# Expert layers' normalisation in five groups of tiles, gate logits from resting weights in four column groups

### What does this kernel compute?

```python
def _layernorm(x, axis=-1, eps=1e-05):
    m = jnp.mean(x, axis=axis, keepdims=True)
    v = jnp.var(x, axis=axis, keepdims=True)
    return (x - m) / jnp.sqrt(v + eps)

# layer 0: experts take the best S * 2 scores
logits = xf @ gate_weight.T
scores = jax.nn.softmax(logits, axis=-1).T
...
# layer 1: two experts for each row
scores = jax.nn.softmax(jnp.einsum('td,ed->te', x, gate_w).astype(jnp.float32), axis=-1)
...
h = h + _L0_ffn_ref(_layernorm(h, axis=-1), ...)
...
h = h + _L1_ffn_ref(_layernorm(h, axis=-1), ...)
```

### What was edited?

In `build_norm` the 41 tiles are worked on in five groups (8, 8, 8, 8 and 9 tiles). VectorE's statistics of the next group are put between the small operations of a group, GpSimd's power is taken for each group, and the normalisations of a group come behind it. Identity and gate weights are loaded behind the first group of `h`. In the logits the gate weights rest, padded from 8 to 32 columns, four times side by side in TensorE's columns; 32 rows of each of up to 16 tiles move past each of the four (512 columns), 16 tiles to one PSUM bank. VectorE turns the 32x32 blocks of the result on the way to SBUF, so that logits lie 32 apart for each tile. In layer 0 the turned rows are now kept for all tiles (`xt`), as in layer 1.

```diff
@@ build_norm @@
-        xs = [sb(f"xs{p}", [GF, G, 2 * 128]) for p in range(2)] if xt is None else None
-        p_l = ctx.enter_context(nc.psum_tensor(pre + "p_l", [128, 512], F32))
-        LOAD = 8
+        LOAD = 8
+        BANK = 16
+        groups = [range(a, b) for a, b in zip(range(0, NTILE - LOAD, LOAD),
+                                              [*range(LOAD, NTILE - LOAD, LOAD), NTILE])]
+        banks = [range(a, min(a + BANK, NTILE)) for a in range(0, NTILE, BANK)]
+        wg = sb("wg", [GF, G, 32])
+        p_l = ctx.enter_context(nc.psum_tensor(pre + "p_l", [128, len(banks), 512], F32))
...
@@ sync @@
-            sp.dma_start(wg[:], gate_in).then_inc(loaded, 16)
-            sp.dma_start(ident[:], ident_in).then_inc(loaded, 16)
+            for k, tiles in enumerate(groups):
+                part = slice(tiles[0], tiles[-1] + 1)
+                sp.dma_start(h[:, part, :], h_in.rearrange(order, p=128)[:, part, :]).then_inc(h_loaded[k], 16)
+                if k == 0:
+                    sp.dma_start(ident[:], ident_in).then_inc(loaded, 16)
+                    sp.dma_start(wg[:], gate_in).then_inc(loaded, 16)
@@ gpsimd @@
-            pool.wait_ge(var_ready, 1)
-            nc.gpsimd.tensor_tensor(rstd[:], var[:], half[:], ALU.pow).then_inc(rstd_ready, 1)
+            for k, tiles in enumerate(groups):
+                part = slice(tiles[0], tiles[-1] + 1)
+                pool.wait_ge(var_ready, k + 1)
+                nc.gpsimd.tensor_tensor(rstd[:, part], var[:, part], half[:, part], ALU.pow).then_inc(rstd_ready, 1)
@@ vector @@
+            def stats_of(k, at, n):
+                if k == len(groups):
+                    return
+                if at == 0:
+                    dve.wait_ge(h_loaded[k], 16)
+                for i in groups[k][at:at + n]:
+                    nc.vector.bn_stats(stats[:, i, :], h[:, i, :]).then_inc(stats_ready, 1)
+
+            def deviations(k):
+                part = slice(groups[k][0], groups[k][-1] + 1)
+                m, v = stats[:, part, 1:5:3], stats[:, part, 2:6:3]
+                dve.wait_ge(stats_ready, groups[k][-1] + 1)
+                nc.vector.tensor_tensor(gap[:, part], m[:, :, 0], m[:, :, 1], ALU.subtract).then_inc(parts_ready, 1)
+                nc.vector.tensor_tensor(var[:, part], v[:, :, 0], v[:, :, 1], ALU.add).then_inc(parts_ready, 1)
+                nc.vector.tensor_tensor(mean[:, part], m[:, :, 0], m[:, :, 1], ALU.add).then_inc(parts_ready, 1)
+                stats_of(k + 1, 0, 2)
+                dve.wait_ge(parts_ready, 3 * k + 3)
...
+                stats_of(k + 1, 2, 1)
+                dve.wait_ge(halves_ready, 3 * k + 3)
+                nc.vector.tensor_tensor(var[:, part], var[:, part], sq[:, part], ALU.add).then_inc(var_ready, 1)
+                stats_of(k + 1, 3, len(groups[k]) + 1)
+
+            stats_of(0, 0, LOAD)
+            for k, tiles in enumerate(groups):
+                deviations(k)
+                dve.wait_ge(rstd_ready, k + 1)
+                for i in tiles:
+                    nc.vector.tensor_scalar(t["rows"][:, i, 0:D], h[:, i, :], mean[:, i:i + 1], rstd[:, i:i + 1],
+                                            ALU.subtract, ALU.mult).then_inc(xn_ready, 1)
+            for b, tiles in enumerate(banks):
+                dve.wait_ge(logits_done, b + 1)
+                nc.vector.transpose(turned_logits[:, tiles[0]:tiles[-1] + 1, :].rearrange("p t e -> p (t e)"),
+                                    p_l[:, b, 0:32 * len(tiles)])
@@ tensor @@
-            def gate_logits(n):
-                pe.wait_ge(xt_copied, n + 1)
-                for k, i in enumerate(pairs[n]):
-                    for g in range(G):
-                        mm = nc.tensor.matmul(p_l[:, i * n_gate:(i + 1) * n_gate],
-                                              turned(n)[:, g, k * 128:(k + 1) * 128], wg[:, g, :],
-                                              start=(g == 0), stop=(g == G - 1))
+            def gate_logits(b):
+                tiles = banks[b]
+                pe.wait_ge(xt_copied, tiles[-1] // 2 + 1)
+                by_tile = xt[:, :, 128 * tiles[0]:128 * tiles[-1] + 128].rearrange("p g (i t) -> p g i t", t=128)
+                for g in range(G):
+                    for j in range(4):
+                        mm = nc.tensor.matmul(p_l[32 * j:32 * j + 32, b, 0:32 * len(tiles)], wg[:, g, :],
+                                              by_tile[:, g, :, 32 * j:32 * j + 32], start=(g == 0), stop=(g == G - 1),
+                                              tile_position=(0, 32 * j), skip_group_check=True)
                 mm.then_inc(logits_done, 1)
-            turn(0)
-            for n in range(len(pairs)):
-                if n + 1 < len(pairs):
-                    turn(n + 1)
-                gate_logits(n)
+            for n, pair in enumerate(pairs):
+                turn(n)
+                if pair[0] % BANK == 2 and n > 1:
+                    gate_logits(pair[0] // BANK - 1)
+            gate_logits(len(banks) - 1)
@@ build_moe0, build_moe1 @@
-  logits=sb("logits", [128, NTILE, n_gate])
+  turned_logits=sb("turned_logits", [128, NTILE, 32]), xt=sb("xt", [GF, G, S])
+  t["logits"] = t["turned_logits"][:, :, 0:E0]
@@ layout @@
-    c["f0_gate_w"] = by_groups(x["L0_ffn_gate_weight"].T)
+    c["f0_gate_w"] = by_groups(np.pad(x["L0_ffn_gate_weight"].T, ((0, 0), (0, 24))))
```

More of the change, by code:

```diff
@@ L1109, in build_norm @@
 @stage
-def build_norm(nc, pre, h_in, ident_in, gate_in, t, n_gate, order, more):
+def build_norm(nc, pre, h_in, ident_in, gate_in, t, order, more):
     with ExitStack() as ctx:
@@ L1117, in sem @@
             return nc.alloc_semaphore(name=pre + name)
-        h, xt, logits, ident = t["h"], t.get("xt"), t["logits"], t["ident"]
-        wg = sb("wg", [GF, G, n_gate])
+        LOAD = 8
+        BANK = 16
+        h, xt, turned_logits, ident = t["h"], t["xt"], t["turned_logits"], t["ident"]
+        groups = [range(a, b) for a, b in zip(range(0, NTILE - LOAD, LOAD),
+                                              [*range(LOAD, NTILE - LOAD, LOAD), NTILE])]
+        banks = [range(a, min(a + BANK, NTILE)) for a in range(0, NTILE, BANK)]
+        pairs = [range(i, min(i + 2, NTILE)) for i in range(0, NTILE, 2)]
+        wg = sb("wg", [GF, G, 32])
         stats = sb("stats", [128, NTILE, 6])
@@ L1127, in build_norm @@
         rstd = sb("rstd", [128, NTILE])
-        xs = [sb(f"xs{p}", [GF, G, 2 * 128]) for p in range(2)] if xt is None else None
         p_x = ctx.enter_context(nc.psum_tensor(pre + "p_x", [128, 2, 512], F32))
-        p_l = ctx.enter_context(nc.psum_tensor(pre + "p_l", [128, 512], F32))
-        LOAD = 8
+        p_l = ctx.enter_context(nc.psum_tensor(pre + "p_l", [128, len(banks), 512], F32))
         loaded = sem("loaded")
         more_in = sem("more_in")
-        h_loaded = [sem(f"h_loaded{k}") for k in range(NTILE // LOAD + 1)]
+        h_loaded = [sem(f"h_loaded{k}") for k in range(len(groups))]
         half_ready = sem("half_ready")
         stats_ready = sem("stats_ready")
-        vec = sem("vec")
+        parts_ready = sem("parts_ready")
+        halves_ready = sem("halves_ready")
         var_ready = sem("var_ready")
@@ L1144, in build_norm @@
         logits_done = sem("logits_done")
-        pairs = [range(i, min(i + 2, NTILE)) for i in range(0, NTILE, 2)]
         block = ctx.enter_context(nc.Block())
-        def turned(n):
-            w = 128 * len(pairs[n])
-            return xt[:, :, 256 * n:256 * n + w] if xt is not None else xs[n % 2][:, :, 0:w]
         @block.sync
         def _(sp):
[L1155 to L1158, removed]
-            sp.dma_start(wg[:], gate_in).then_inc(loaded, 16)
-            sp.dma_start(ident[:], ident_in).then_inc(loaded, 16)
+            for k, tiles in enumerate(groups):
[4 more added lines that the diff above has]
+                    sp.dma_start(wg[:], gate_in).then_inc(loaded, 16)
             for dst, src in more:
@@ L1195, in _ @@
-            dve.wait_ge(logits_done, len(pairs))
-            nc.vector.tensor_copy(logits[:], p_l[:, 0:NTILE * n_gate].rearrange("p (t e) -> p t e", e=n_gate)
-                                  ).then_inc(vec, 1)
+            def stats_of(k, at, n):
[5 more added lines that the diff above has]
+                    nc.vector.bn_stats(stats[:, i, :], h[:, i, :]).then_inc(stats_ready, 1)
@@ new lines, in deviations @@
+            def deviations(k):
[7 more added lines that the diff above has]
+                dve.wait_ge(parts_ready, 3 * k + 3)
+                nc.vector.scalar_tensor_tensor(sq[:, part], gap[:, part], 0.25, gap[:, part], ALU.mult, ALU.mult
+                                               ).then_inc(halves_ready, 1)
+                nc.vector.tensor_scalar(var[:, part], var[:, part], 1.0 / D, EPS, ALU.mult, ALU.add
+                                        ).then_inc(halves_ready, 1)
+                nc.vector.tensor_scalar(mean[:, part], mean[:, part], 0.5, None, ALU.mult).then_inc(halves_ready, 1)
```

(22 more changed lines are left out.)

### What does the profiler show before the change?

The page is one execution under the profiler, slowest core; times in us unless marked ns, Lnnn a source line. Parts: engine busy times, 40 slices in busy tenths (PEclk is TensorE's granted clock), DMA queues, the critical chain, the costliest instruction groups (busy, mean ns, idle before and its releaser), DMA issues. The chain is left out here.

```text
span 2560.1 us, 62443 instructions
## 1 busy us (share of the span) xinstructions
PE 2167.4 (85%) x23250; PEld 1808.4 (71%) x23250; DVE 1319.8 (52%) x3135; ACT 861.2 (34%) x2076; POOL 958.0 (37%) x1365
## 2 busy tenths in 40 slices
PE   4699999995714599999995999999999957496993
PEld 4588888884713499999994888888888847144662
DVE  6277777775268622222222556665666652552444
ACT  0134444441105522322222444444444411022552
POOL 5133333331000187777753222222222201373444
PEclk9699999997555599999996999999999985697996
DMA  8100000012004187677752111111111131122335
GB/s 179 46 23 24 24 24 24 24 27 80 3 0 138 48 206 180 173 175 180 174 123 46 30 31 27 29 31 31 31 31 31 29 111 28 42 72 74 99 100 218
DMA packets 125845, 189.90 MB, mean 74 GB/s; under 512 B 20046, under 2 KB 104508, under 8 KB 125053
## 3 DMA queue, kind: packets, MB, share of 16 engines
q0 software_dynamic: 40512, 100.93, 15.8%
q1 hardware_dynamic: 83710, 86.95, 11.6%
q10 hardware_dynamic: 1536, 0.89, 0.1%
HBM read 137.51 MB, written 60.12 MB: 77 GB/s over the span
## 5 line engine op out<-in xcount | busy, mean ns | idle before, releaser
L1953 PE MATMUL s_p_h<-s_xt,s_w 96*128 96x256 f32 x1152 | 298.8, 381 | 3.1 <-DMA s_w<-in_f_w,s_at 3.1
L941 ACT ACTIVATE a_ex<-a_p_s,a_ntop 128x164 f32<-128x164 f32 (+1 forms) x512 | 168.6, 396 | 373.8 <-DVE a_ntop L864 373.8
L864 DVE TENSOR_REDUCE a_ntop<-a_p_s 128x3 f32<-128x492 f32 x192 | 116.5, 607 | 261.6 <-PE a_p_s L1033 205.2
L1930 ACT ACTIVATE s_hid<-s_p_h,s_w 128x256 f32<-128x256 f32 x288 | 136.5, 474 | 321.0 <-PE s_p_h L1953 321.0
L1964 PE MATMUL s_p_y<-s_w,s_hid 128*128 128x192 f32 x1152 | 235.8, 326 | 0.3 <-ACT s_hid L1930 0.3
L1953 PEld LDWEIGHTS s_p_h<-s_xt,s_w 96*128 96x128 f32 x1152 | 209.5, 191 | 19.9 <-issue 3.5
L1964 PEld LDWEIGHTS s_p_y<-s_w,s_hid 128*128 128x128 f32 x1152 | 204.0, 190 | 16.4 <-issue 1.0
L347 DVE TENSOR_TENSOR a_outer<-a_p_e,a_v0x 128x984 f32<-128x984 f32 x128 | 151.4, 1182 | 94.5 <-ACT a_v0x L432 58.3
L1023 PE MATMUL a_p_s<-a_qk,a_qh_a 128*32 128x164 f32 x2688 | 181.0, 308 | 0.0
L1023 PE MATMUL a_p_s<-a_qk,a_qh_b 128*32 128x164 f32 x1344 | 179.7, 306 | 0.0
L1866 POOL DMA_INDIRECT h<-s_y,s_at x96 | 152.7, 1591 | 35.5 <-issue 34.9
(11 more groups left out here) (330 smaller groups left out, 4806.1 us busy)
## 6 DMA issues: line engine op xcount, KB each, us to landing
slots<-in_a_pad SPq DMA_DIRECT2D x32, 272.8 KB, 3.1
s_x<-slots SPq DMA_DIRECT2D x45, 194.0 KB
a_hb<-h SPq DMA_DIRECT2D x128, 63.0 KB
a_hres<-h SPq DMA_DIRECT2D x128, 63.0 KB
f_h<-h SPq DMA_DIRECT2D x10, 768.0 KB, 8.9
s_back<-picked SPq DMA_DIRECT2D x12, 576.0 KB, 7.9
rows<-f_rows SPq DMA_DIRECT2D x1, 4100.0 KB
h<-a_hnew SPq DMA_DIRECT2D x64, 63.0 KB
```

The lines of the kernel that those rows point to most:

```text
L864: nc.vector.tensor_reduce(ntop[0:rows, QG * k:QG * k + n], p_s[0:rows, k % 2, 0:n * T].rearrange("p (i t) -> p i t", i=n), AX, ALU.max, ne ...
L941: a = nc.scalar.activation(ex[k % 3][0:rows, sl, :], p_s[0:rows, k % 2, sl * T:(sl + 1) * T], ACT.Exp, bias=ntop[0:rows, at:at + 1])
L1930: nc.scalar.activation(hid[k % NR][:], p_h[:, k % 2, 0:PC], ACT.Gelu_apprx_tanh, bias=w2[s][:, B1 + k:B1 + k + 1]).then_inc(gelu_done, 1)
L1953: mm = nc.tensor.matmul(p_h[:, k % 2, 0:PC], w1[s][:, g * H0 + k * 128:g * H0 + (k + 1) * 128], xt[s % 2][:, g, :], start=(g == 0), stop=( ...
```

### What were the times without the change?

| what | value |
|---|---|
| median of 3 runs | 2570.25 us (2565.97 to 2571.46) |
| the profiled execution's own time | 2561.9 us |
| its span in the profile | 2560.1 us |
| TensorE busy (PE) | 2167.4 us, 85% |
| VectorE busy (DVE) | 1319.8 us, 52% |
| ScalarE busy (ACT) | 861.2 us, 34% |
| GpSimd busy (POOL) | 958.0 us, 37% |
| normalisation of layer 0: first statistics, end of the logits' copy | 625.4 us, 697.3 us |
| normalisation of layer 1: first statistics, end of the logits' copy | 2099.8 us, 2170.4 us |

### What was expected?

TensorE, starting late and working 51 us at half clock, was taken to bound the stage; with VectorE bounding next, it shrinks from 71 us to about 34 to 36 us, twice: 72 us less, 2498 us, range 2482 to 2524 us.

### Faster or slower?

Run time went down by 2.6%.

The changed kernel takes 2501.23 us (median of 10 runs, 2487.49 to 2511.17) against 2568.33 us for the kernel before (10 runs, 2553.20 to 2576.44). The ratio is 0.9739 with a 95% interval of 0.9711 to 0.9767: 67 us less, between 60 and 74.

A forecast was written before the change was run, and what follows sets the result against it.

The forecast's parts named there:

- Which engine bounds the stage before: Norm stage before the change: TensorE bounds it, starting only after all statistics and a 6.96 us power, then working 51 us.
- The prices given for one pair of tiles: TensorE's old work per pair: four transposes 0.21 us apart and eight turned-row loads of 0.23 us, about 2.4 us.
- The price of the new logits: Logits with resting gate weights: scaled from attention 1's four matmuls at once in 0.14 us, about 9 us at half clock.
- The early start: With groups, TensorE starts about 6 to 7 us behind the first statistics instead of 21, after 16 tiles' statistics.
- The bound passes to VectorE: Changed stage: 10.8 us statistics, 12 us normalisation, five chains of 6 to 8 us; VectorE ends about 30 us in.
- The tail: End of the changed stage: last pair's transposes, copy, nine tiles' logits (about 2 us) and turn add 3 to 4 us.
- The strongest way to the other side: Column groups run in turn (35 us logits), short powers slow, strided logits slow gates: 2578 us; slower had chance 0.02.

### Why was the prediction right?

The main cause of the measured 67 us is that TensorE no longer loads the turned rows as weights, tile by tile, to compute logits. With the resting gate weights alone the kernel took 2505.69 us, 57 us less than before (46 to 67); with the five groups alone it took 2543.81 us, 20 us less (13 to 27). At the same half clock (0.50 granted), the old logits take 1.57 us for each pair of tiles in the trace of the kernel before (660.69 to the next transposes at 662.26), some 32 us for 41 tiles; the new ones take 3.64 us for 16 tiles, some 9 us for 41.

```profile
660.69 1.71 PE L1226 MATMUL n_p_l<-n_wg,n_xs 96*128 96x8 f32 x8
...
662.26 1.07 PE L1218 MATMUL n_p_x<-f_ident,f_rows 128*96 128x128 f32 x4
```

- **Which engine bounds the stage before.** The prediction said TensorE, which starts late and then works for 51 us at half clock. That was right: with the groups alone TensorE started 8.0 us behind the first statistic, its work up to the end of the logits' copy still took 50.7 us, and the two stages shrank from 71.9 and 70.6 us to 58.7 and 57.7 us, no more. The prices given for one pair of tiles are a little off: four transposes at 0.21 us and eight loads at 0.23 us make 2.7 us, while pairs follow one another every 2.43 us; the sum went on with 2.4 us.
- **The price of the new logits.** The prediction took it from attention 1, where four column groups run at once: about 9 us for 41 tiles at half clock. (The factors it names give 4.6 us; 9 us comes out because each f32 matmul stands as two instructions in the trace.) The trace shows 3.64 us for 16 tiles at half clock, which makes 9.3 us for 41. With two column groups instead of four, 16 tiles took 3.63 us instead of 1.92 us at full clock. The Trainium skill states the same (TensorEngine Tiling (Array Packing), Key Properties): tiles operate independently, and different tiles can execute weight loads and matmuls in parallel.
- **The early start.** Predicted 6 to 7 us behind the first statistic, measured 7.1 and 7.3 us. GpSimd's power of 8 columns took 1.64 us beside a busy VectorE, where the prediction had 1.4 us. VectorE waited 0.55, 0.44, 0.44, 0.18 and 1.91 us for it in the five groups of layer 0; in the last, no statistics are left to fill the time.
- **The bound passes to VectorE.** Predicted end of the normalisation about 30 us behind the first statistic, measured 30.5 and 30.8 us. In the middle of the stage VectorE is busy 11.11 us of 12.00 us and TensorE 8.38 us.
- **The tail, which was too small.** Between the last normalisation and the end of the stage the prediction put 3 to 4 us; it took 5.0 us in layer 0 (669.74 to 674.75) and 6.5 us in layer 1 (2107.12 to 2113.63). It had counted the last pair's transposes and the last nine tiles' logits. But the logits of tiles 16 to 31 stand behind the second pair of the last group in TensorE's order, and there they kept TensorE until 670.8 us in layer 0 (1.92 us at full clock) and until 2109.7 us in layer 1 (2.92 us, begun at half clock), with the last three pairs' transposes behind them. This is read from the trace alone; no run moved these logits. The tail is thus 1.0 and 2.5 us above the upper end of its price, and the two stages gave 69.6 us where 72 us had been forecast. (The forecast's parts, about 30 us and 3 to 4 us, make 33 to 34 us; it put the stage at 34 to 36 us, which took up some of this.) Luck kept the miss small: the last nine tiles' logits, priced at about 2 us at half clock, took 1.18 us in both layers because the clock was full by then, which the prediction hadn't counted on.
- **The strongest way to the other side** (column groups one behind another, slow short powers, slower gates, 2578 us) met none of its three conditions: the logits run four at once, a power of 8 columns takes 1.64 us, and the gate's first reduction over the logits takes 496 ns in both kernels. What lies behind the two stages took 1402.5 and 389.7 us before and takes 1401.6 and 389.1 us now.

That the median came within 4 us of the forecast is in part luck too: the runs of the changed kernel spread over 24 us, and the one long spell that the traces show lies outside the changed stages (see the last section).

The two halves don't add up. By the stages' length in the traces the groups alone bring 26 us and the resting weights alone 57 us, 83 us in all, and both together 69.6 us. Once TensorE's work is short, VectorE's 30 us and the tail set the stage, and the groups can take away only 7.5 and 5.3 us of it (43.1 to 35.6 us and 42.6 to 37.3 us, with the resting weights alone and with both).

One part is open. With the resting weights alone the clock rose to full and the stage took 43 us, where 45 to 49 us had been expected, the upper end at half clock throughout. So up to some 6 us in each layer may be the clock's, but no run held the clock at half with the new logits, and none had the old logits at full clock.

### What carries over to other kernels?

Where a matmul moves very few columns past a large resting operand (here 8 columns past 128), the weight loads can be its price: then let the narrow operand rest, in as many column groups as it fits, and move the wide one. Price such a rewrite from a place in the same kernel that already uses the form, and look for what bounds the stage next: there, an earlier start is worth only what the new bound leaves. When two halves of a change shorten the same stretch, time each alone; their gains don't add up.

### What did the hardware show beside that?

**TensorE's clock rose when the old logits were gone, though the engine was then less busy.** With turned rows as weights, TensorE was busy 15.40 us of 15.40 us in a stretch of the stage, and the granted clock stayed at 0.50 (1.2 GHz) through all 51 us, with the groups alone and in the kernel before. With the resting weights alone, TensorE stood idle and then did nothing but transposes: the clock was 0.50 for the first 2 us, 0.71 on the mean over the next 2 us, and 1.00 (2.4 GHz) from there on, before any logits had run, with TensorE busy 3.27 us of 3.60 us. In layer 1 of the same run it was 0.50 from 2096.8 to 2100.8 us and 1.00 from 2100.8 to 2104.6 us, again before the logits. The Trainium skill says of transposes that the full clock doesn't engage for them (TensorE: Matmul & The Clock Gate, Part 4: PE-mode transpose). These f32 transposes differ from that: the clock went to full while TensorE ran nothing else.

**Code that the change doesn't touch took 13.8 us more in one execution than in another.** The stage of layer 0 was reached at 625.4 us in the kernel before, at 626.6 and 627.7 us with either half alone, but at 639.2 us in the changed kernel and at 639.5 us with two column groups. The stretch of attention 0 from 64 to 250 us, first in the kernel before and then in the changed one (the window, its length, then busy us and, in brackets, instructions of PE, PEld, DVE, ACT and POOL, then the granted clock, the DMA share and GB/s):

```profile
64.00:250.00 186.00, 163.80 (x1736) 136.42 (x1737) 108.26 (x215) 60.58 (x127) 53.65 (x170) 0.87 0.12 30
```

```profile
64.00:250.00 186.00, 164.16 (x1588) 136.60 (x1587) 101.82 (x205) 55.39 (x115) 47.70 (x153) 0.80 0.12 32
```

TensorE is as busy in both but finishes 1588 matmuls instead of 1736, at a mean clock of 0.80 instead of 0.87. A difference of two spans can hold such a spell; the length of the changed stage itself does not.

The other executions split in a like manner. Of twelve of the changed kernel, five took 2487 to 2495 us at a mean granted clock of 0.903 to 0.906, and seven, the profiled one among them, 2500 to 2511 us at 0.895 to 0.898. The four with the resting weights alone took 2504 to 2508 us at 0.902 to 0.905; beside the five of the changed kernel with such a clock that is some 14 us more, though not measured side by side, and the lengths of the stages say 12.8 us. Only one execution of each kernel has a trace, so it isn't shown that the same spell makes the split, nor what brings it on.
